# Experts' second products with both parts of w2 as one moving operand of 512 columns

**Trace summary.** How to read it: one execution, slowest core, us unless ns; L and a number is a source line. 1 busy time by engine, 2 the same in 40 slices (tenths; PEclk the granted TensorE clock), 3 DMA queues, 4 the chain that set the end, 5 groups by cost and what they waited for, 6 DMA issues and landing times.

```text
span 205.1 us, 3841 instructions; the slowest of 8 cores (202.8 to 205.1 us)
## 1 busy us (share of the span) xinstructions
PE 184.2 (90%) x1340; PEld 169.0 (82%) x1340; DVE 150.2 (73%) x302; ACT 131.4 (64%) x313; POOL 80.5 (39%) x80
## 2 busy tenths in 40 slices
PE   7679899898898999999899999999778798999983
PEld 7578789787687899999899999864667798998973
DVE  5335876899865877899987866967587959664683
ACT  4344655571168779973876776885558989855081
POOL 6375500096223600066333023663926467740100
PEclk9979999999999999999999999999999999999999
DMA  6899999103291005959699999999910000000001
GB/s 143 191 284 238 297 428 315 38 3 26 78 289 70 0 0 173 286 192 256 205 240 275 319 290 251 343 224 256 249 40 2 0 5 0 0 3 0 0 3 51
DMA packets 9668, 31.10 MB, mean 152 GB/s; under 512 B 1090, under 2 KB 5714, under 8 KB 6898
## 3 DMA queue, kind: packets, MB, share of 16 engines
q1 hardware_dynamic: 6578, 26.93, 43.7%
q0 software_dynamic: 2560, 3.15, 11.8%
q10 hardware_dynamic: 512, 0.79, 1.4%
HBM read 26.38 MB, written 0.26 MB: 130 GB/s over the span
## 4 chain that ended last, share of the span: by engine, by line
PE 55%; DVE 15%; DMA 9%; ACT 8%; issue 7%; SPq 2%; POOL 1%; DVEq 0%; ACTq 0%
PE bank L477 26%; PE bank L792 9%; DMA k_low<-k 6%; DMA ring<-in_rows 4%; DVE xn L1281 3%; PE bank L889 3%; PE bank L591 3%; ACT ex L388 3%; PE bank L377 3%; PE bank L498 2%; DVE prob_lo L412 2%; DVE x L1274 2%; PE bank L624 2%; PE bank L810 2%; PE bank L722 2%
## 5 line engine op out<-in xcount | busy, mean ns | idle before, releaser
L477 PE MATMUL bank<-slots_sb,ring 128*128 128x128 f32 x256 | 30.0, 275 | 0.0
L424 POOL TENSOR_TENSOR ex<-ex,row_inv 128x512 f32<-128x512 f32 x20 | 21.7, 1085 | 20.0 <-DVE row_inv L409 20.0
L477 PEld LDWEIGHTS bank<-slots_sb,ring 128*128 128x128 f32 x256 | 29.3, 192 | 0.0
L792 PE MATMUL bank<-w_s,h_s 128*128 128x256 f32 x192 | 24.9, 286 | 1.0 <-issue 1.0
L792 PEld LDWEIGHTS bank<-w_s,h_s 128*128 128x128 f32 x192 | 23.5, 191 | 1.3 <-issue 1.3
L415 POOL TENSOR_TENSOR eo_s<-eo_raw,eo_s 128x256 fp32r<-128x256 f32 x7 | 8.3, 1184 | 41.0 <-ACT eo_s L1130 41.0
L1119 ACT ACTIVATE ex<-bank,small_sb 128x128 f32<-128x128 f32 x64 | 18.0, 384 | 4.6 <-PE bank L477 4.5
L412 DVE TENSOR_TENSOR w_s<-ring,w_s 128x1024 fp32r<-128x1024 f32 x16 | 19.5, 1217 | 0.2 <-ACT w_s L1065 0.2
L388 ACT ACTIVATE ex<-bank,neg_max 128x256 f32<-128x256 f32 x32 | 14.9, 474 | 5.5 <-DVE neg_max L403 5.2
L1065 ACT ACTIVATE w_s<-ring 128x1024 fp32r<-128x1024 f32 x16 | 17.0, 1074 | 2.2 <-PE bank L792 1.9
L591 PE MATMUL bank<-ex,v_pad 128*128 128x256 f32 x64 | 16.2, 380 | 0.4 <-DVE xT L1283 0.4
(11 more groups left out here) (217 smaller groups left out, 491.3 us busy)
## 6 DMA issues: line engine op xcount, KB each, us to landing
ring<-in_w SPq DMA_DIRECT2D x16, 1024.0 KB, 11.9
k_both<-k POOLq DMA_DIRECT2D x8, 256.0 KB, 8.5
k_low<-k SPq DMA_DIRECT2D x8, 256.0 KB, 8.4
kv_raw<-in_w_kv SPq DMA_DIRECT2D x2, 768.0 KB, 13.5
sT_raw<-in_slotsT SPq DMA_DIRECT2D x1, 1024.0 KB, 8.0
slot_raw<-in_slots SPq DMA_DIRECT2D x1, 1024.0 KB, 16.8
b_sb<-in_b POOLq DMA_DIRECT2D x8, 128.0 KB, 8.4
ring<-in_w_q SPq DMA_DIRECT2D x1, 1024.0 KB, 16.0
```

Of the source, the lines that this page charges most:

```text
L424: nc.gpsimd.tensor_tensor(ex[:, u % 4, :, :], ex[:, u % 4, :, :], row_inv[:, u % 4, :].unsqueeze(2).to_broadcast([P, 2, N]), ALU.mult).the ...
L477: last = nc.tensor.matmul(dst, l, r, start=i == 0, stop=i == len(prods) - 1)
L792: last = nc.tensor.matmul(bank(O0 + e % 2)[:, 0:D], l, r, start=hc == 0 and i == 0, stop=hc == HT - 1 and i == 2)
```

**Old kernel.**

| | us |
|---|---|
| median of 3 runs | 206.0 (205.97 to 207.16) |
| the profiled execution, its own time | 206.94 |
| the profiled execution, span of its slowest core (core 1) | 205.1 |
| the other cores' spans | 202.8 to 203.8 |
| PE busy on core 1 | 184.2 (90%) |
| DVE (VectorE) busy | 150.2 (73%) |
| ACT (ScalarE) busy | 131.4 (64%) |
| POOL (GpSimd) busy | 80.5 (39%) |

**Reference program.**

```python
slots = jnp.einsum('bnd,bnes->besd', xn, dispatch)
h = jnp.einsum('besd,edh->besh', slots, w1) + b1[None, :, None, :]
h = jax.nn.gelu(h, approximate=False)
eo = jnp.einsum('besh,ehd->besd', h, w2) + b2[None, :, None, :]
eo = eo.reshape(b, e * s, DIM)
out = jnp.einsum('bmd,bnm->bnd', eo, combine)
```

**Modification.** The high part of h is multiplied by both parts of w2 at once: the moving operand has 512 columns, and the high-by-high and the high-by-low sums stand side by side in the two halves of the bank. The low part of h is multiplied by the high part of w2 into the first half, as before. VectorE then adds the bias to the second half, waits for that result, and adds the first half.

```diff
-        eo_last = sem("eo_last")
+        eo_last, eo_low = sem("eo_last"), sem("eo_low")
...
-                    for i, (l, r) in enumerate(terms(h_s[:, e % 2, 0, hc, :], h_s[:, e % 2, 1, hc, :],
-                                                     w2_s[:, 0, hc, :], w2_s[:, 1, hc, :])):
-                        last = nc.tensor.matmul(bank(O0 + e % 2)[:, 0:D], l, r, start=hc == 0 and i == 0,
-                                                stop=hc == HT - 1 and i == 2)
+                    nc.tensor.matmul(bank(O0 + e % 2)[:, :], h_s[:, e % 2, 0, hc, :], w2_s[:, :, hc, :], start=hc == 0,
+                                     stop=hc == HT - 1, skip_group_check=True)
+                    last = nc.tensor.matmul(bank(O0 + e % 2)[:, 0:D], h_s[:, e % 2, 1, hc, :], w2_s[:, 0, hc, :],
+                                            start=False, stop=hc == HT - 1, skip_group_check=True)
...
-                nc.vector.tensor_tensor(eo_raw[:, e % 2, :], bank(O0 + e % 2)[:, 0:D], b2[:, e % 2, :],
+                nc.vector.tensor_tensor(eo_raw[:, e % 2, :], bank(O0 + e % 2)[:, D:2 * D], b2[:, e % 2, :],
+                                        ALU.add).then_inc(eo_low, 1)
+                dve.wait_ge(eo_low, e + 1)
+                nc.vector.tensor_tensor(eo_raw[:, e % 2, :], bank(O0 + e % 2)[:, 0:D], eo_raw[:, e % 2, :],
                                         ALU.add).then_inc(eo_made, 1)
```

**Effect.** Run time went up by 0.51%.

| | before | after |
|---|---|---|
| median of 9 runs, us | 206.0 (205.73 to 207.79) | 207.51 (207.18 to 208.07) |
| ratio to before | | 1.0051, 95% interval 1.0029 to 1.0072 |
| profiled execution, its own time, us | 206.94 | 207.22 |
| its spans by core, us | 202.8 to 205.1 | 203.7 to 205.4 |

A forecast was written before the change was run, and what follows sets the result against it. The prediction took TensorE to set the pace of most of the experts' stage, with VectorE paying for the change. Its terms, +0.4 - 0.65 + 0.45 = +0.2 us, gave 206.2 us, range 205.0 to 207.3.

The forecast's parts named there:

- all three terms of the sum: Experts' stage: +0.4 us new wait in output(2), -0.65 us gain of experts 2 to 6, +0.45 us addition at the end.
- What a long product saves: TensorE's products with w2: each expert gains 0 to 0.18 us, taken as 0.13; experts 2 to 6 gain 0.65 us.
- hopeful bound: Long product on TensorE: at best 216 ns, the spacing of 12 plain float32 products of 256 columns.
- The cost up to output(3): Before output(2), the first two experts' gain is lost; at its fifth chunk, w2's second low half adds some 0.4 us wait.
- The cost in the end: Expert 6's bias and the low half behind it lead to the k_low copies; VectorE's addition there costs +0.45 us.
- The strongest counter-case: Experts' stage: long products reach 216 ns, slack absorbs waits; seven experts' gain of 1.3 us against 0.45 gives 205.1 us.

**Why the prediction was right or wrong.**

The forecast was a time that hardly moves, 206.2 us, up by 0.2 us, in a range from 205.0 to 207.3. Measured was a loss of 1.05 us by the ratio, between 0.6 and 1.5, which puts the time at 207.05 us, inside the range; the median of its nine runs, 207.51 us, lies outside. The mean span of the eight cores rose by 1.6 us against 22 later runs of the kernel before. So the direction was right, and the size was too small, by a factor of five by the ratio and of more than seven by the medians, because all three terms of the sum were mis-sized, and all of them on the same side: +0.4 - 0.65 + 0.45 us were forecast, and +0.88 - 0.25 + 0.91 us measured in the experts' stage. That the ratio still came out inside the range is in part luck: the nine runs of before that it was taken from had a mean of 206.4 us, the 22 later ones one of 206.05.

In what follows, output(e) stands for TensorE's products of expert e with w2, the changed ones; behind each, VectorE adds the bias, ScalarE and GpSimd split the sum into a high and a low part, and VectorE goes on with the second half of w2's low part for the next expert. The k_low copies bring the second attention a low part of its keys, and the SyncE queue starts them behind the last of w2's low parts.

**The main cause of the measured loss** is the second, dependent addition on VectorE, at four of its eight places: those of experts 0, 1, 6 and 7. With this addition alone, and TensorE's work untouched, the experts' stage (from the first of the changed products to the residual addition behind the experts) took 55.34 us, against 53.50 before and 55.03 with the whole change. With the long products alone it took 53.25 us. With the change for experts 0 and 1 alone it took 54.47 us, for experts 6 and 7 alone 54.41 us.

**What a long product saves: mis-sized.** The prediction took 0.13 us for each expert, between bounds of 0 and 0.18. The long products alone saved 0.22 us over the four turns from output(3) to output(7), on the mean of the cores. One output(e) there took 2.955 us on every core before; with the long products it took 2.90 us on some cores and 2.86 on others, so 0.05 or 0.09 less; why two levels stays open. The fourth turn, from output(6) to output(7), became only 0.02 us shorter, as TensorE waits in it anyway (0.36 us on core 0 before). A product of 512 columns took 0.23 to 0.24 us, nearly twice the 0.12 of one of 256: the time goes with the columns. The rows of plain float32 products, which gave the hopeful bound of 0.216 us, belong to another data type. The Trainium skill, TensorE: Matmul & The Clock Gate, "Back-to-back issue gap", gives N/2.4 ns and a fixed 2.5 ns for the isolated gap of one warm matmul (at the full clock) with N columns; an estimate from this page is that taking away 8 of 24 products saves 8 x 2.5 ns = 0.02 us for each expert. The traces agree with it that the fixed part is small, but have it larger (0.05 or 0.09 us for 8 products is 7 or 12 ns each), and they differ on the time per column: 512 columns took about 235 ns, not 216.

**The cost up to output(3): half of it missed.** The prediction had TensorE waiting 0.4 us more in the middle of output(2), since w2's second low half, which VectorE makes behind the addition, was just in time before. That wait came, at 0.41 us. But it also counted on VectorE's idle time to hide the addition for expert 0. It doesn't, because this idle time is itself a wait for ScalarE, which waits for VectorE. ScalarE works in order: the high part of expert 0's output first, and behind it the gelu of expert 2, whose hidden products are being made meanwhile. In the kernel before, on core 0 (output(0) began at 82.80 us):

```profile
87.72 0.42 ACT L1130 ACTIVATE eo_s<-eo_raw 128x256 fp32r<-128x256 f32 x1 [0.65 <-DVE eo_raw L1409]
88.05 1.13 ACT L1119 ACTIVATE ex<-bank,small_sb 128x128 f32<-128x128 f32 x4
```

And after, on core 0 (output(0) began at 83.81 us):

```profile
89.19 0.42 ACT L1130 ACTIVATE eo_s<-eo_raw 128x256 fp32r<-128x256 f32 x1 [1.15 <-DVE eo_raw L1412]
89.51 2.15 ACT L1119 ACTIVATE ex<-bank,small_sb 128x128 f32<-128x128 f32 x8
```

From the first of the changed products to this gelu there are 5.25 us before and 5.70 us after: the 0.45 us of the addition pass to the gelu, from there to the split of h of expert 2 on VectorE (90.66 us after), and at last to output(2), which started 0.46 us later. VectorE hands the delay on there because it has no idle time from that split up to the first half of w2's low part that output(2) waits for. One reason is a long low part of h, here in the kernel before on core 0, with GpSimd at work beside it:

```profile
89.73 3.39 DVE L412 TENSOR_TENSOR h_s<-ex,h_s 128x512 fp32r<-128x512 f32 x1
90.00 1.31 POOL L1513 TENSOR_TENSOR xn<-comb 128x512 f32<-128x512 f32 x1
```

The same operation took 0.69 us one expert earlier (at 85.19 us). It took 3.38 to 3.40 us here on all cores; that GpSimd's sums cause it was not tested. With the change for experts 0 and 1 alone, output(3) came 0.93 us late; 0.88 with the whole change.

**The cost in the end: half of it missed.** The prediction had one addition, that of expert 6, on the chain to the k_low copies, 0.45 us. For the copies that is right: with the change for experts 6 and 7 alone their first one was issued 0.44 us later. But between output(7) and the residual addition 0.91 us were measured, with the whole change and with that for experts 6 and 7 alone. VectorE has no idle time from the bias of expert 6 to that of expert 7, in the kernel before either (core 0):

```profile
130.37 0.42 DVE L1409 TENSOR_TENSOR eo_raw<-bank,b_sb 128x256 f32<-128x256 f32 x1
130.70 1.22 DVE L412 TENSOR_TENSOR w_s<-ring,w_s 128x1024 fp32r<-128x1024 f32 x1
131.83 0.97 DVE L412 TENSOR_TENSOR combT<-comb,combT 128x256 fp32r<-128x256 f32 x1
132.72 1.22 DVE L412 TENSOR_TENSOR wq<-ring,wq 128x1024 fp32r<-128x1024 f32 x1
133.86 0.41 DVE L1409 TENSOR_TENSOR eo_raw<-bank,b_sb 128x256 f32<-128x256 f32 x1
```

So both of its second additions count. The prediction followed only the chain that the profile listed, the one through the copies. The other one, through VectorE, the residual addition and the norm to the queries, lay close behind it or ahead of it: in the kernel before, cores 0, 2 and 3 did not wait for the copies at all.

**The k_low copies: a wait that the sum did not have.** In the profiled execution of the kernel before, four cores were held back by the copies at the start of the second attention, by 0.5 to 1.6 us, and in that of the kernel after one, by 0.41 us. So between these two executions only 1.05 of the stage's 1.53 us are left at that point. That the ratio also says 1.05 us doesn't show that the copies hide a part of the loss. With only experts 6 and 7 changed, the scores of the profiled execution started 0.4 us later than in that of before, and yet the mean span over all runs rose by 0.9 us, as much as the stage; and the whole change raised it by 1.6. The profiled execution of before lay above the mean of its kernel, with a mean span of 203.5 us against 203.2 over 22 later runs, and in the traces of the five other kernels the copies held back one core of forty. Why they came late in that one execution stays open.

**The strongest counter-case** of the prediction, long products at 0.216 us with all waits absorbed and 205.1 us, failed at both of its conditions: a long product took 0.23 to 0.24 us, and the second addition and the waits behind it cost 0.88 us up to output(3) and 0.91 us in the end.

**What to carry to other kernels.**

Price the added operation on the engine that takes it over at every place at which it stands, by one question: who waits for this engine next, and does that engine hand the delay back? Idle time on an engine is slack only if its releaser doesn't hang on the same engine; here VectorE's 0.38 us of idle time before a split of h was ScalarE waiting for VectorE, one operation earlier. Merging matmuls that stay as many columns in all saved 7 to 12 ns here for each instruction that went, so it has to be free elsewhere. And the chain that a profile lists is one chain of one core in one execution: look at several cores for the second-longest, and at the spans of other executions before a wait in one trace is taken for the kernel's.

**What the runs showed of the hardware.**

- A fp32r product of 512 columns started the next one after 0.23 to 0.24 us, one of 256 after 0.12 us, both at the full granted clock. There is little fixed cost to save: with 8 long products in place of 16 short ones, an expert's products took 2.90 or 2.86 us in place of 2.955.
- Two additions of 128x256 on VectorE, each 0.42 us long, started 0.45 us apart when the second waited for the first's result, and an operation that needs no such result started 0.34 us behind. So the dependence costs 0.11 us on top. The Trainium skill, Perfetto Trace Analysis, "DVE / Act Engine Instruction (TENSOR_ADD, Activation, etc)", has the semaphore update leave only when the write is acknowledged, which is also the end that the profile shows. By that the dependent start can't come before the end of the first, and the trace agrees: 88.28 + 0.42 = 88.70, and the second started at 88.73. The rows are of the kernel after, core 0:

```profile
88.28 0.42 DVE L1409 TENSOR_TENSOR eo_raw<-bank,b_sb 128x256 f32<-128x256 f32 x1
88.73 0.42 DVE L1412 TENSOR_TENSOR eo_raw<-bank,eo_raw 128x256 f32<-128x256 f32 x1
89.07 1.22 DVE L412 TENSOR_TENSOR w_s<-ring,w_s 128x1024 fp32r<-128x1024 f32 x1
```
